# Norms of a mixing stage moved from VectorE to ScalarE, with small scale arithmetic and two residual passes placed anew

## The diff under test

The two norms of the mixing stage are applied on ScalarE (scale `rstd`, bias `-mean*rstd`, the bias computed on GpSimd) and no longer on VectorE. The statistics of the first norm move to the end of the period before. Two passes leave GpSimd for VectorE: the residual sum into `xx`, and the low part of the MR mix. The `tensor_scalar` steps of the expert scales become `tensor_tensor` with constant tiles, the two shifts one instruction each. TensorE transposes the first norm's rows ahead of the first two key products, not behind them.

```diff
 # GpSimd, in a period
                     rstd_of(0, m_mv[0], m_eps[0], m_rstd[0], p + 2)
+                    shift_of(0, p + 2)
...
                     rstd_of(1, m_mv[1], m_eps[1], m_rstd[1], p + 1)
+                    shift_of(1, p + 1)
...
-                if there(p):
-                    pool.wait_ge(*m_ldx[u].at(s + 1))
-                    pool.wait_ge(*m_x1.at(p + 1))
-                    pool.tensor_tensor(xx[u][:], xx[u][:], xn[u][:], ALU.add).then_inc(*m_acc.one)
...
-                if there(p + 1) and not first and not second:
-                    low_pool(MR, p + 1, flo[0], fhi[0])
+            def shift_of(k, n):
+                pool.tensor_scalar(nmr[k][:], mv[k][:, :, 0:1].rearrange("p a b -> p (a b)"), -1.0, None,
+                                   ALU.mult).then_inc(*m_neg[k].one)
+                pool.wait_ge(*m_neg[k].at(n))
+                pool.wait_ge(*m_rstd[k].at(n))
+                pool.tensor_tensor(nmr[k][:], nmr[k][:], rstd[k][:], ALU.mult).then_inc(*m_shift[k].one)
 # ScalarE
+            def normal(k, src, n):
+                act.wait_ge(*m_shift[k].at(n))
+                for j in range(BJ):
+                    last = act.activation(hn[:, j, :], src[:, j, :], ACT.Identity, scale=rstd[k][:, j:j + 1],
+                                          bias=nmr[k][:, j:j + 1])
+                last.then_inc(*m_hn[k].one)
...
+                if there(p + 1):
+                    act.wait_ge(*m_tp[1].at(p))
+                    normal(0, xn[1 - u], p + 2)
                 if there(p - 1):
...
                     act.activation(tc[:], ps[:, 6:8, :], ACT.Tanh, scale=0.5).then_inc(*m_tc.one)
+                if there(p + 1):
+                    turned(0, ht, p + 1, 1 - u, 2, LG1, LB1)
                 keys(0, 1)
-                if there(p + 1):
-                    turned(0, ht, p + 1, 1 - u, 2, LG1, LB1)
+                if there(p):
+                    if there(p + 1):
+                        act.wait_ge(*m_tp[0].at(p + 2))
+                    act.wait_ge(*m_tp[1].at(p))
+                    normal(1, xn[u], p + 1)
 # VectorE
-                if there(p + 1):
-                    dve.wait_ge(*m_ldn[1 - u].at(s + 1 + u))
-                    spread(0, xn[1 - u], m_stats[0], m_mv[0], p + 2)
+                if first:
+                    dve.wait_ge(*m_ldn[0].at(1))
+                    spread(0, xn[0], m_stats[0], m_mv[0], 1)
...
-                    normalise(0, xn[1 - u], hn, m_rstd[0], p + 2, m_hn[0])
...
-                    normalise(1, xn[u], hn, m_rstd[1], p + 1, m_hn[1])
...
                     mixed(MV, p + 1, 0, ht[1 - u])
                 keys(2)
+                if there(p):
+                    dve.wait_ge(*m_ldx[u].at(s + 1))
+                    dve.tensor_tensor(xx[u][:], xx[u][:], xn[u][:], ALU.add).then_inc(*m_acc.one)
...
-                if first or second:
+                if there(p + 1):
                     low(MR, p + 1, flo[0], fhi[0])
...
-                    dve.tensor_scalar(pw2[:], big[:], 1e-30, None, ALU.max).then_inc(*w_big.one)
+                    dve.tensor_tensor(pw2[:], big[:], tiny[:], ALU.max).then_inc(*w_big.one)
                     dve.wait_ge(*w_big.at(e + 1))
-                    dve.tensor_scalar(pw2[:].bitcast(I32), pw2[:].bitcast(I32), 24, 23, ALU.logical_shift_right,
+                    dve.tensor_tensor(pw2[:].bitcast(I32), pw2[:].bitcast(I32), by24[:],
+                                      ALU.logical_shift_right).then_inc(*w_shr.one)
+                    dve.wait_ge(*w_shr.at(e + 1))
+                    dve.tensor_tensor(pw2[:].bitcast(I32), pw2[:].bitcast(I32), by23[:],
                                       ALU.logical_shift_left).then_inc(*w_pow.one)
                     dve.wait_ge(*w_pow.at(e + 1))
-                    dve.tensor_scalar(pwi[:], pw2[:], 2.0 ** 50, None, ALU.mult).then_inc(*w_inv.one)
+                    dve.tensor_tensor(pwi[:], pw2[:], to50[:], ALU.mult).then_inc(*w_inv.one)
+                    dve.tensor_tensor(unscale[:, bass.ds(e, 1), :].rearrange("p a b -> p (a b)"), pw2[:], to50[:], ALU.mult)
                     dve.wait_ge(*w_inv.at(e + 1))
                     dve.reciprocal(scl[:], pwi[:]).then_inc(*w_scl.one)
-                    dve.tensor_copy(unscale[:, bass.ds(e, 1), :].rearrange("p a b -> p (a b)"), pwi[:])
...
+                if there(p + 2):
+                    dve.wait_ge(*m_ldn[u].at(s + 2))
+                    dve.wait_ge(*m_hn[0].at(p + 2))
+                    spread(0, xn[u], m_stats[0], m_mv[0], p + 3)
                 expert_low(1)
                 expert_low(2)
 # TensorE
-                keys(0)
-                keys(1)
                 if there(p + 1):
                     pe.wait_ge(*m_hn[0].at(p + 2))
                     pe.wait_ge(*m_x1.at(p + 1))
                     turn(hn, 2).then_inc(*m_tp[0].one)
+                keys(0)
+                keys(1)
```

More of the change, by code:

```diff
@@ L71 @@
 WALL = WVAL + KQ * H
-N_CONST = 17
+N_CONST = 21
 R_EXP = (12, 24)
@@ L168, in build @@
         rstd = [tensor(f"rstd{k}", [P, BJ], F32) for k in range(2)]
+        nmr = [tensor(f"nmr{k}", [P, BJ], F32) for k in range(2)]
         big = tensor("big", [P, 3], F32)
@@ L171, in build @@
         pwi = tensor("pwi", [P, 3], F32)
+        tiny = tensor("tiny", [P, 3], F32)
+        to50 = tensor("to50", [P, 3], F32)
+        by24 = tensor("by24", [P, 3], I32)
+        by23 = tensor("by23", [P, 3], I32)
         scl = tensor("scl", [P, 3], F32)
@@ L267, in build @@
         m_st = [D(f"m_st{u}") for u in range(2)]
-        m_stats, m_mv, m_eps, m_rstd, m_hn, m_ht, m_dif = (
-            [Signal(f"{n}{k}") for k in (1, 2)] for n in ("m_stats", "m_mv", "m_eps", "m_rstd", "m_hn", "m_ht", "m_dif"))
+        m_stats, m_mv, m_eps, m_rstd, m_neg, m_shift, m_hn, m_ht, m_dif = (
+            [Signal(f"{n}{k}") for k in (1, 2)]
+            for n in ("m_stats", "m_mv", "m_eps", "m_rstd", "m_neg", "m_shift", "m_hn", "m_ht", "m_dif"))
         m_tp = [Signal(f"m_tp{k}", 2) for k in (1, 2)]
@@ L289, in build @@
                                                          Signal("w_big"), Signal("w_pow"), Signal("w_scl"))
-        w_inv = Signal("w_inv")
+        w_shr, w_inv = Signal("w_shr"), Signal("w_inv")
         w_hi, w_lo, w_st = Signal("w_hi"), Signal("w_lo"), D("w_st", 2)
@@ L481, in _ @@
         def _(pool):
-            credit(pool, m_wkv, m_acc, e_added, *(m_low[m] for m in (MV, MR, CMR, CMK)))
+            credit(pool, m_wkv, e_added, *(m_low[m] for m in (MV, CMR, CMK)))
             n_const = 0
-            for t, v in ((halfneg[:], -0.5), (id32[:], 0.0), (id16[:], 0.0), (before[:], 0.0), (ones[:], 1.0), (ones16[:], 1.0),
+            for t, v in ((tiny[:], 1e-30), (to50[:], 2.0 ** 50), (by24[:], 24), (by23[:], 23), (halfneg[:], -0.5), (id32[:], 0.0), (id16[:], 0.0), (before[:], 0.0), (ones[:], 1.0), (ones16[:], 1.0),
                          (hn[:, 0, :], 0.0), (ht[0][:, :, 0:1], 0.0), (h2t[0][:, :, 0:1], 0.0)):
@@ L704, in mix_act @@
                     act.activation(tc[:], ps[:, 6:8, :], ACT.Tanh, scale=0.5).then_inc(*m_tc.one)
-                keys(0, 1)
                 if there(p + 1):
                     turned(0, ht, p + 1, 1 - u, 2, LG1, LB1)
+                keys(0, 1)
+                if there(p):
[3 more added lines that the diff above has]
+                    normal(1, xn[u], p + 1)
                 if at_period(p, -1):
@@ L805, in _ @@
         def _(dve):
-            credit(dve, n_xn, m_delta, m_av, m_rw, m_rwlo, m_x1, m_u, m_x2, *m_mix.values(), m_low[MK],
+            credit(dve, n_xn, m_delta, m_av, m_rw, m_rwlo, m_x1, m_u, m_x2, *m_mix.values(), m_low[MK], m_low[MR], m_acc,
                    e_h, e_xtlo, e_htlo)
@@ L1047, in mix_dve @@
                     dve.tensor_tensor(xn[u][:], rows(2), xn[u][:], ALU.add).then_inc(*m_x1.one)
-                if there(p + 1):
-                    dve.wait_ge(*m_tp[1].at(p))
-                    normalise(0, xn[1 - u], hn, m_rstd[0], p + 2, m_hn[0])
                 if first:
```

## What the kernel has to compute

```python
xn = layernorm(x)                                  # x: 4 sequences of 1024 rows, 256 wide
# mixing stage (attn), with hh the row before in the sequence:
h  = layernorm(xn) * ln1_g + ln1_b
k, v, r = (h * tm + hh * (1 - tm)) @ W.T           # one tm and one W for each
x1 = xn + (sigmoid(r) * wkv(k, v)) @ Wo.T
h  = layernorm(x1) * ln2_g + ln2_b
kv = silu((h * cm_mk + hh * (1 - cm_mk)) @ Wkey.T) @ Wval.T
attn = x1 + sigmoid((h * cm_mr + hh * (1 - cm_mr)) @ Wcr.T) * kv
# expert stage (ffn): top 2 of 8 experts for each row, on xn
ffn = sum over chosen e of w_e * ((silu(xn @ w1[e].T) * (xn @ w3[e].T)) @ w2[e].T)
out = x + attn + ffn
```

## The kernel as it stood

| | before |
|---|---|
| time, median of 3 runs | 884.04 us (882.85 to 884.64) |
| the profiled execution | 885.08 us, span 883.3 us |
| TensorE matmul busy | 750.1 us, 85% of the span |
| VectorE busy | 528.2 us, 60% |
| GpSimd busy | 402.8 us, 46% |
| ScalarE busy | 356.1 us, 40% |

### Its profile

How to read it: one execution, slowest core, us unless ns; L and a number is a source line. 1 busy time by engine, 2 the same in 40 slices (tenths; PEclk the granted TensorE clock), 3 DMA queues, 4 the chain that set the end, 5 groups by cost and what they waited for, 6 DMA issues and landing times. The chain is left out here.

```text
span 883.3 us, 13450 instructions
## 1 busy us (share of the span) xinstructions
PE 750.1 (85%) x3894; PEld 518.4 (59%) x3895; DVE 528.2 (60%) x879; ACT 356.1 (40%) x534; POOL 402.8 (46%) x307
## 2 busy tenths in 40 slices
PE   3946346489899989898989998999999999999981
PEld 3944334366666656566657655666666666666551
DVE  5958897976878787878874633333344333343330
ACT  2312013246364646464563413434444444444340
POOL 3612365545362635344352502555555555555532
PEclk9957557699999999999999999999999999999997
DMA  8550000040504223150505386433333333333332
GB/s 323 195 190 0 1 18 7 0 167 1 187 28 152 64 92 121 43 171 0 191 1 191 113 363 220 97 61 58 54 56 59 59 54 55 58 59 50 57 43 24
DMA packets 41408, 81.31 MB, mean 92 GB/s; under 512 B 3904, under 2 KB 33600, under 8 KB 40096
## 3 DMA queue, kind: packets, MB, share of 16 engines
q1 hardware_dynamic: 27744, 62.28, 19.5%
q0 software_dynamic: 13632, 18.62, 13.1%
HBM read 50.48 MB, written 30.41 MB: 92 GB/s over the span
## 5 line engine op out<-in xcount | busy, mean ns | idle before, releaser
L613 POOL DMA_INDIRECT out<-yb,slot_to x71 | 112.5, 1584 | 142.8 <-issue 113.8
L1424 PE MATMUL ps<-ew,xthi 128*128 x568 | 147.1, 382 | 1.9 <-SPq L475 1.7
L1171 DVE SCALAR_TENSOR_TENSOR hh<-ps,gsc,sa 128x512 f32<-128x512 f32 x71 | 53.3, 751 | 153.9 <-ACT sa L768 153.9
L1296 PE MATMUL ps<-sk,wval 128*128 128x512 f32 x256 | 119.0, 594 | 2.2 <-ACT sk L691 2.2
L768 ACT ACTIVATE sa<-ps,unx 128x512 f32<-128x512 f32 x71 | 48.8, 688 | 148.6 <-PE ps L1424 148.6
L1444 PE MATMUL ps<-ew,hthi 128*128 x568 | 97.0, 273 | 3.0 <-DVE htlo L1178 3.0
L604 POOL DMA_INDIRECT xg<-xn_scratch,slot_from x71 | 70.1, 988 | 49.3 <-PE ps L1270 30.9
L1424 PEld LDWEIGHTS ps<-ew,xthi 128*128 128x128 f16 x568 | 55.9, 98 | 54.2 <-issue 3.9
L1424 PE MATMUL ps<-ew,xtlo 128*128 x284 | 85.0, 381 | 0.0
L1178 DVE TENSOR_TENSOR htlo<-ps,hthi 128x512 f16<-128x512 f32 x71 | 49.1, 692 | 52.3 <-ACT hthi L775 52.3
L544 POOL TENSOR_TENSOR clo<-mixf_c,chi 128x1024 fp32r<-128x1024 f32 x16 | 40.2, 2512 | 85.3 <-ACT chi L680 83.1
(11 more groups left out here) (179 smaller groups left out, 1538.9 us busy)
## 6 DMA issues: line engine op xcount, KB each, us to landing
stage<-wexp_in SPq DMA_DIRECT2D x8, 1536.0 KB, 9.8
ew<-ew_scratch SPq DMA_DIRECT2D x16, 768.0 KB, 9.0
ew_scratch<-ehi SPq DMA_DIRECT2D x8, 768.0 KB, 3.3
ew_scratch<-elo SPq DMA_DIRECT2D x8, 768.0 KB, 5.4
x<-x_in SPq DMA_DIRECT2D x8, 512.0 KB, 8.4
xn_scratch<-xq SPq DMA_DIRECT2D x8, 512.0 KB, 5.7
xx<-x_in SPq DMA_DIRECT2D x8, 512.0 KB, 3.4
xn<-xn_scratch SPq DMA_DIRECT2D x8, 512.0 KB, 3.8
```

Of the source, the lines that this page charges most:

```text
L613: pool.indirect_dma_start(out=out, out_offset=rows_of(slot_to, i), in_=yb[i % YR][:], in_offset=None, compute_op=ALU.add).then_inc(*e_add.one)
L1171: dve.scalar_tensor_tensor(hh[u][:], ps[:, 4 - 2 * u, :], gsc[:, bass.ds(i, 1)], sa[u][:], ALU.mult, ALU.mult).then_inc(*e_h.one)
L1296: last = pe.matmul(ps[:, m, :], wval[:, a:a + P], sk[q % 3][:], start=(q == 0), stop=(q == KQ - 1))
L1424: last = pe.matmul(ps[:, bank, :], t[u][:, c * P:(c + 1) * P], ew[:, bass.ds(off + (part + w + c * F), F)], start=(c == 0 and n == 0), sto ...
```

## A guess before measuring

TensorE was taken as the mixing stage's limit, busy 44.3 of 47.7 us a period. Net 1.5 us times eight is 12 us, plus 4 us in the second period: 884 less 16 is 868 us, between 858 and 879.

## On the chip

The kernel now needs 0.76% more time.

The changed kernel took 890.80 us (median of 7 runs, 888.2 to 893.88) against 884.04 us (median of 7 runs of the kernel before): a ratio of 1.0076, 95% interval 1.0051 to 1.0102. The forecast was 868 us and faster.

The account below looks back on a forecast made before the run.

Parts of the forecast that it names:

- The first norm's rows are ready when the transpose comes, so 0.8 us of waits go: Mixing stage: first norm's statistics taken a period earlier, so TensorE's 0.8 us wait for both hn transposes goes.
- Another 0.7 us of smaller waits go, as the first mixes follow sooner: Mixing stage: an estimated 0.7 us of smaller waits goes along with the hn waits, as first mixes follow sooner.
- the way to the other side: VectorE, in order behind xx's landing and the statistics, costs TensorE 0.8 us a period net: 890 us; slower given 0.08.
- The exchange of tensor_scalar for tensor_tensor frees little: Expert scales: shifts took 2.32 us, ending with GpSimd's av*rb; tensor_tensor with two SBUF operands should stand as well.
- GpSimd is free sooner, so 0.9 of 1.7 us of the wait for the output projection's low part goes: Output projection's flo wait: GpSimd loses two passes, reaches low parts and av*rb about a microsecond sooner, saving 0.9 us.
- uu, the gated values, comes later, for 0.9 us of new wait: Statistics (1.39 us and aggregation) ahead of the last two elo delay uu and its transposes: about 0.9 us new wait.
- 4 us fall in the second period: Second period, where routing fills VectorE (62.3 of 70 us): the norms' leaving gives some 4 us more.
- Net 1.5 us a period, times eight: Mixing stage: savings less the new uu wait come to 1.5 us in each of eight periods, 12 us.

## Afterwards

### Why the prediction was wrong

**The main cause.** The changed kernel is 6.8 us slower because two new waits hold its periods, and each hides the other's removal. One is VectorE's wait for xx: the residual sum stands on VectorE ahead of the low part of the first mix, on which TensorE waits 1.46 us; VectorE comes to the sum 17.6 us into a steady period, and xx lands at 22.3 us. It lands late because the store that empties its buffer is sent 2.4 us behind a 1.5 MB load of expert weights and takes 8.9 us in the median (before the change it was sent 6.1 us behind it and took 5.3 us). With that weights load alone put behind the xx load, the store took 2.9 us in the median, the steady periods fell from 49.0 to 47.3 us and the kernel took 885.6 us. The other is the new start of the period: TensorE takes the transposes of the first norm ahead of two key products, and the rows come late, by 1.45 us in a steady period and by 6.39 us in the third. With the old start order alone (key products ahead of the transposes) the kernel took 894.6 us, since the wait for xx took up what was won and TensorE's granted clock fell behind it in three periods; with the old start order and the weights load behind xx it took 873.7 us, with steady periods of 45.9 us.

Step by step:

- *The first norm's rows are ready when the transpose comes, so 0.8 us of waits go.* This step failed. The statistics were early, but GpSimd takes rstd behind its 2.40 us low part of the keys' mix, then needs 1.08 and 1.92 us for two tiny steps beside VectorE's elo pair (0.23 and 1.04 us before the change), and ScalarE adds 2.08 us. That this order on GpSimd makes the rows late is read from the trace; no run moved it. The rows came 1.45 us late in a steady period and 6.39 us late in the third, and the two key products that used to fill this time now stood behind the transposes. Taking this order back is worth 1.4 us a period (47.3 to 45.9 us), once xx no longer holds it.
- *Another 0.7 us of smaller waits go, as the first mixes follow sooner.* This failed in the kernel as changed. The first mix was ready, but its low part stood behind the residual sum, which waited 4.67 us for xx; TensorE waited 1.46 us. The forecast named this wait as the way to the other side, with 890 us, but gave slower a chance of 0.08 only. That 890 us lies near the 890.8 us measured is in part luck: it came from 0.8 us in each of eight periods, while the runs show 1.3 us in each of five, 5.5 us in the third and a gain in the second. In the kernel before, the same sum moved to the same place took 882.4 us: TensorE waited there too, 1.1 to 1.4 us a period, but got it back at the period's end. VectorE came to the sum at 20.6 us of the period there and xx had landed at 20.9 us. What was missed is that VectorE without the norms comes to the sum 2.9 us sooner, while xx lands 1.4 us later: the statistics ahead of elo send the weights 1.0 us later, and the store behind them, though sent 2.6 us sooner, ends later.
- *The exchange of tensor_scalar for tensor_tensor frees little.* Right: the three-element shift took 2.39 us against 2.32 us, until GpSimd's product was done.
- *GpSimd is free sooner, so 0.9 of 1.7 us of the wait for the output projection's low part goes.* Right in size, but not in where it shows: from the product of the squares, with which the expert scales start, to the next output projection a steady period takes 14.16 us and took 15.06 us. The maximum of the scales had stood 1.30 us beside GpSimd's low part of the keys' mix and took 0.15 us. In the changed kernel that low part ends no sooner in the period (37.5 us), and the squares come 2.2 us later; with the old start order and the weights load behind xx it ends at 34.9 us, as forecast sooner, with 14.2 us for the same stretch. The wait itself fell only from 1.72 to 1.64 us in the mean, as TensorE too came there sooner: a wait of 0.45 us of the last value product ahead of it went.
- *uu, the gated values, comes later, for 0.9 us of new wait.* Right in kind and nearly in size: 0.77 us.
- *4 us fall in the second period.* That period fell from 80.55 to 76.50 us, by which part of the change was not isolated. But the third rose from 50.09 to 55.55 us, where the 6.39 us wait lies and the granted clock was 0.91 (0.97 before); the old start order gave 2.6 us of that back, the old start order with the weights load behind xx 4.1 us, and how the rest divides was not isolated.
- *Net 1.5 us a period, times eight.* In the kernels with both waits out of the way it is 1.8 us (47.7 to 45.9 us), so the mechanism of the gain was there, and the two waits stood in front of it. But only five periods are steady: with the old start order and the weights load behind xx they gave 9.4 us together (238.7 to 229.3 us) in place of the 12 us forecast.

### What to carry to other kernels

When work leaves an engine that runs in order, ask which transfers it will now start sooner or later, behind which large transfer in the same queue they fall, and how much sooner the engine itself will stand before what they bring; a load that waits for a store pays for what the queue holds ahead of that store. Put a pass that waits for a transfer behind whatever feeds the engine that sets the pace: with the old start order, the same pass two places later gave the same steady periods (45.9 us) as on the engine it came from. Where a change moves several things, undo them in pairs as well: here the old start order alone gave +3.8 us, the residual sum back on GpSimd alone -4.0 us, and both -15.9 us.

### What the runs showed of the hardware

- A 512 KB store took a median of 8.9 us sent 2.4 us behind a 1.5 MB load and 2.9 us with that load behind it. By the Trainium skill's "DMA: Bandwidth & Descriptors", section "Queues, rings and completion order", each DMA engine consumes descriptors in ring order; the two times agree.
- VectorE's tensor_tensor on 128 by 3 elements stood 2.39 us while GpSimd's 2.39 us product ran, and two GpSimd steps on 128 by 4 took 1.08 and 1.92 us in place of 0.23 and 1.04 us beside VectorE's elo pair. By the Trainium skill's "SBUF — State Buffer", section "Who interferes with whom", a VectorE instruction with two SBUF inputs contends with a GpSimd instruction that reads SBUF; the trace of the changed kernel agrees, and three elements stood for the whole product, where the next step of the same size took 0.16 us. In the kernel before, a tensor_scalar of the same size, with one SBUF input, had stood 2.32 us beside the same product of GpSimd.
- With the two key products put back ahead of the transposes, and nothing else, TensorE idled 2.7 us and its granted clock then fell from 1.00 to 0.67 in the mean of the next 4 us: a matmul of 512 columns went from 0.39 to 0.63 us. Three of four such waits (2.7 to 3.1 us) were followed by a fall, and those periods took 50.4 to 50.8 us; the fourth, of 3.0 us, was not, and its period took 49.2 us. So a wait can cost 1.2 to 1.6 us beyond its own length. In the changed kernel the period from 325.35 us had a granted clock of 0.97, though none of its waits ahead of the fall was longer than 1.63 us, and still took 49.02 us, as its neighbours at 1.00 did: there the slower products ran while xx was on its way.
